# Pairwise feature tower: products in runs of eight units, one of them copied to SBUF by ScalarE and multiplied last

## The edit

Batches become eight units instead of four, but for the first sixteen units of the kernel; a stage's last batch has six. A batch is summed behind the sixth unit of the next (`LAG` 6, or the fourth where the next batch has four), so runs of eight units of products come between sums; `prod` gets fourteen buffers. In each run of seven units or more, the third unit (or the fourth, if the third mixes factors) has its `kp` copied by ScalarE to a buffer in SBUF, which frees the `kp` buffer. VectorE multiplies that unit from SBUF behind the other units of the run, so waits on `prod_done` go by its new order. Half of the transposes stand behind a sum, and half in the middle of a run.

```diff
-PROD_RING = 12
-LAG = 3
+PROD_RING = 14
+LAG = 6
-BATCH_UNITS = (4, 4, 4, 4)
+BATCH_UNITS = (8, 8)
+FIRST_BATCH_UNITS = (4, 4, 4, 4)
+SPILL_AT = 2
-            for n in BATCH_UNITS:
+            for n in BATCH_UNITS if c or st else FIRST_BATCH_UNITS:
+def runs():
+    out = [[]]
+    for u in range(UNITS):
+        out[-1].append(u)
+        if BATCH_OF[u] and u == summed_behind(BATCH_OF[u] - 1):
+            out.append([])
+    return out
+def spilled_units():
+    out = []
+    for run in runs()[1:-1]:
+        if len(run) >= 7:
+            out += [u for u in run[SPILL_AT:SPILL_AT + 2] if one_factor(u)][:1]
+    return out
+DVE_ORDER = [u for run in runs() for u in [u for u in run if u not in SPILLED] + [u for u in run if u in SPILLED]]
+DONE_AT = {u: i + 1 for i, u in enumerate(DVE_ORDER)}
-TRANSPOSE_AT = [0, 0, 0, 1, 2, 4, 7, 10, 13, 16, 19, 23, 27, 31, 35, 39, 43, 47, 51, 55, 59, 61, 65, 69, 73, 77, 81,
+TRANSPOSE_AT = [0, 0, 0, 1, 2, 4, 7, 10, 13, 16, 20, 22, 27, 30, 35, 38, 42, 46, 50, 54, 58, 62, 66, 68, 72, 76, 80,
...
+        spill_sb = sb("spill_sb", [P, 2, ROWS])
...
+            def spill(u):
+                i = SPILLED.index(u)
+                if i:
+                    act.wait_ge(prod_done, DONE_AT[SPILLED[i - 1]])
+                act.wait_ge(kp_done, u + 1)
+                nc.scalar.activation(spill_sb[:, :, :], kp[u % KP_RING][:, :, :], ACT.Copy).then_inc(spilled, 1)
...
                 for m in fours_at(u):
                     mix_copies(st, m)
+                if u in SPILLED:
+                    spill(u)
...
-            for u in range(UNITS):
+            summed = 0
+            for u in DVE_ORDER:
...
+                    columns = spill_sb if u in SPILLED else kp[u % KP_RING]
...
-                        kp[u % KP_RING][:, :, :].rearrange("p q (i n) -> p (q i) n", i=UNIT_SLOTS),
+                        columns[:, :, :].rearrange("p q (i n) -> p (q i) n", i=UNIT_SLOTS),
...
-                if u >= KP_RING:
-                    pe.wait_ge(prod_done, u - KP_RING + 1)
+                if u - KP_RING in SPILLED:
+                    pe.wait_ge(spilled, SPILLED.index(u - KP_RING) + 1)
+                elif u >= KP_RING:
+                    pe.wait_ge(prod_done, DONE_AT[u - KP_RING])
```

More of the change, by code:

```diff
@@ L161, in summed_behind, with one_factor, done_through @@
     return first + min(LAG, n) - 1
+def runs():
[5 more added lines that the diff above has]
+    return out
+def one_factor(u):
+    st = UNIT[u][0]
+    return len({factor_place(st, tile) for x in unit_slots(u) for tile in SLOT[x]}) == 1
+def spilled_units():
[4 more added lines that the diff above has]
+    return out
+SPILLED = spilled_units()
+DVE_ORDER = [u for run in runs() for u in [u for u in run if u not in SPILLED] + [u for u in run if u in SPILLED]]
+DONE_AT = {u: i + 1 for i, u in enumerate(DVE_ORDER)}
+def done_through(n):
+    return max(DONE_AT[u] for u in range(n))
 def chunk_end(st, c):
@@ L180, in mixed_free @@
               if tile[1][1] is not None and mixed_place(*tile[1]) in places]
-    return max(before) + 1 if before else 0
+    return done_through(max(before) + 1) if before else 0
 def gather_order():
@@ L207, in group_event @@
     return next(e for e, (s, first, n, raws) in enumerate(EVENT) if s == st and first <= k < first + n)
-TRANSPOSE_AT = [0, 0, 0, 1, 2, 4, 7, 10, 13, 16, 19, 23, 27, 31, 35, 39, 43, 47, 51, 55, 59, 61, 65, 69, 73, 77, 81,
-                85, 89, 93, 97, 101, 105, 109, 113, 117, 121, 123, 127, 131, 135, 139, 143, 147, 151, 155, 159, 163,
-                167, 171, 175, 179, 183, 185, 189, 193, 197, 201, 205, 209, 213, 217, 221, 225]
+TRANSPOSE_AT = [0, 0, 0, 1, 2, 4, 7, 10, 13, 16, 20, 22, 27, 30, 35, 38, 42, 46, 50, 54, 58, 62, 66, 68, 72, 76, 80,
+                84, 88, 92, 96, 100, 104, 108, 112, 116, 120, 124, 128, 130, 134, 138, 142, 146, 150, 154, 158, 162,
+                166, 170, 174, 178, 182, 186, 190, 192, 196, 200, 204, 208, 212, 216, 220, 224]
 assert len(TRANSPOSE_AT) == len(EVENT)
@@ L308, in pairwise_tower @@
         prod_done = sem("prod_done")
+        spilled = sem("spilled")
         reduced = sem("reduced")
@@ L413, in evacuate @@
                 if st >= 2 and k == 0:
-                    act.wait_ge(prod_done, unit_at(st - 1, 0))
+                    act.wait_ge(prod_done, done_through(unit_at(st - 1, 0)))
                 act.wait_ge(transposed, e + 1)
@@ L494, in _ @@
                 make_hot(i)
-            for u in range(UNITS):
+            summed = 0
+            for u in DVE_ORDER:
                 st, s = UNIT[u]
-                if u < PROD_RING and u % HOT_UNITS == 0:
+                if u < HOT_UNITS * len(LOOKUP) and u % HOT_UNITS == 0:
                     dve.wait_ge(transposed, group_event(0, LOOKUP[u // HOT_UNITS]) + 1)
@@ L501, in _ @@
                     add_dense(st - 1)
-                if u >= PROD_RING and BATCH_OF[u - PROD_RING] != BATCH_OF[u - PROD_RING - 1]:
-                    dve.wait_ge(reduced, BATCH_OF[u - PROD_RING] + 1)
+                if u >= PROD_RING and BATCH_OF[u - PROD_RING] >= summed:
+                    summed = BATCH_OF[u - PROD_RING] + 1
+                    dve.wait_ge(reduced, summed)
                 tiles = [tile for x in unit_slots(u) for tile in SLOT[x]]
@@ L507, in _ @@
                     place = factor_place(st, tiles[0])
-                    dve.wait_ge(kp_done, u + 1)
+                    if u in SPILLED:
+                        dve.wait_ge(spilled, SPILLED.index(u) + 1)
+                    else:
+                        dve.wait_ge(kp_done, u + 1)
+                    columns = spill_sb if u in SPILLED else kp[u % KP_RING]
                     nc.vector.tensor_tensor(
                         prod[:, u % PROD_RING, :, :].rearrange("p q (i n) -> p (q i) n", i=UNIT_SLOTS),
-                        kp[u % KP_RING][:, :, :].rearrange("p q (i n) -> p (q i) n", i=UNIT_SLOTS),
+                        columns[:, :, :].rearrange("p q (i n) -> p (q i) n", i=UNIT_SLOTS),
                         pair[:, place:place + 1, :].broadcast_to([P, 2 * UNIT_SLOTS, WIDTH]),
@@ L584, in reductions @@
                     pe.wait_ge(z_out, st * (FC - 1) + c)
-                pe.wait_ge(prod_done, first + n)
+                pe.wait_ge(prod_done, done_through(first + n))
                 for t, u, i, q in tiles:
@@ L599, in mlp_step @@
                 if i < KP_RING:
-                    pe.wait_ge(prod_done, UNITS + i - KP_RING + 1)
+                    pe.wait_ge(prod_done, DONE_AT[UNITS + i - KP_RING])
                 else:
```

## The computation

```python
e = jnp.stack([tbl_f[ids[:, f]] for f in range(32)], axis=1)   # 1024 x 32 x 64, float32
p, q = e[:, ROW], e[:, COL]                                    # the 496 pairs of fields
kp = jnp.einsum('bpj,ipj->bpi', p, kernel)                     # a 64x64 matrix for each pair
z = jnp.sum(kp * q, axis=-1)                                   # 1024 x 496
h = jnp.concatenate([z, dense_ctx], axis=1)
h = jnp.maximum(h @ W_top1 + b_top1, 0.0)                      # 512 -> 512
h = jnp.maximum(h @ W_top2 + b_top2, 0.0)                      # 512 -> 256
y = h @ W_top3                                                 # 256 -> 1
```

## Baseline

| | |
|---|---|
| median of three executions | 436.36 us |
| the profiled execution's own time, and its span | 436.6 us, 434.8 us |
| TensorE matmul busy | 427.4 us (98%) |
| of it products L572, sums L589, transposes L556 | 233.6, 120.3, 26.6 us |
| VectorE, ScalarE, GpSimd busy | 300.6 us (69%), 70.9 us (16%), 232.2 us (53%) |
| granted TensorE clock | 0.9 or more of full speed in every slice; mean 1.0 |
| the chain that ended last | TensorE 88%, GpSimd 7%, issue 2%, DMA 2% |

### Profiler output for the unedited kernel

One profiled execution on the slowest core, in us unless ns is written; L12 is line 12 of the kernel. 1 busy time (PEld: TensorE's weight loads), 2 busy tenths in 40 slices (PEclk: granted clock), 3 DMA queues, 4 the chain that ended last, 5 costly groups with the idle time before them and its releaser, 6 DMA issues.

```text
span 434.8 us, 10124 instructions
## 1 busy us (share of the span) xinstructions
PE 427.4 (98%) x4308; PEld 285.0 (66%) x4308; DVE 300.6 (69%) x300; ACT 70.9 (16%) x154; POOL 232.2 (53%) x249
## 2 busy tenths in 40 slices
PE   8989999999999999999999999999999999999997
PEld 6655676667667776666767776666667777754442
DVE  4767677787787777787787777787788778850000
ACT  1221111011211101112201110112111010101121
POOL 4777777777777666666766666667666000000000
PEclk9999999999999999999999999999999999999999
DMA  8555354441221111111211111111151000000000
GB/s 244 153 155 136 87 168 131 125 113 26 41 42 26 38 23 26 35 26 23 42 37 24 35 24 24 35 26 38 32 180 35 5 2 14 2 2 1 0 2 0
DMA packets 16513, 23.62 MB, mean 54 GB/s; under 512 B 5778, under 2 KB 9618, under 8 KB 16340
## 3 DMA queue, kind: packets, MB, share of 16 engines
q1 hardware_dynamic: 8080, 14.72, 11.1%
q0 software_dynamic: 7808, 8.01, 10.0%
q10 hardware_dynamic: 580, 0.23, 0.2%
HBM read 20.85 MB, written 0.00 MB: 48 GB/s over the span
## 4 chain that ended last, share of the span: by engine, by line
PE 88%; POOL 7%; issue 2%; DMA 2%; ACT 0%
PE kp L572 48%; PE z_ps L589 25%; POOL raw L399 7%; PE kp L610 6%; PE tr_ps L556 5%; PE kp L616 3%; DMA ids_sb<-in_ids 1%; DMA raw<-in_tbl,ids_sb 1%; PE kp L623 0%; ACT prod L461 0%
## 5 line engine op out<-in xcount | busy, mean ns | idle before, releaser
L509 DVE TENSOR_TENSOR prod<-kp,pair 128x1024 f32<-128x1024 f32 x224 | 260.1, 1218 | 81.4 <-PE kp L572 80.2
L399 POOL DMA_INDIRECT raw<-in_tbl,ids_sb x244 | 231.7, 949 | 104.0 <-issue 64.9
L572 PE MATMUL kp<-pair,k_sb 64*128 64x256 f32 x1984 | 233.6, 384 | 0.0
L572 PEld LDWEIGHTS kp<-pair,k_sb 64*128 64x128 f32 x1984 | 184.5, 186 | 34.9 <-DVE prod L509 7.0
L589 PE MATMUL z_ps<-prod,ones_sel 128*32 128x256 f32 x1984 | 120.3, 382 | 0.0
L589 PEld LDWEIGHTS z_ps<-prod,ones_sel 128*32 128x32 f32 x1984 | 58.0, 110 | 53.2 <-DVE prod L509 14.2
L417 ACT ACTIVATE pair<-tr_ps 128x256 f32<-128x256 f32 x63 | 24.2, 383 | 233.0 <-PE tr_ps L556 222.7
L556 PEld LDWEIGHTS tr_ps<-ident,raw 128*128 128x128 f32 x122 | 12.3, 140 | 28.0 <-issue 28.0
L519 DVE TENSOR_TENSOR prod<-kp,pair 128x512 f32<-128x512 f32 x48 | 30.0, 680 | 0.0
L556 PE MATMUL tr_ps<-ident,raw 128*128 128x128 f32 x122 | 26.6, 299 | 3.5 <-DMA raw<-in_tbl,ids_sb 3.5
L610 PE MATMUL kp<-z_sb,k_sb 128*128 128x512 f32 x64 | 28.0, 595 | 0.0
(11 more groups left out here) (15 smaller groups left out, 20.2 us busy)
## 6 DMA issues: line engine op xcount, KB each, us to landing
k_sb<-in_kd SPq DMA_DIRECT2D x14, 512.0 KB, 3.8
raw<-in_tbl,ids_sb POOLq DMA_INDIRECT x244
pair<-pair SPq DMA_DIRECT2D x32, 64.0 KB
k_sb<-in_small SPq DMA_DIRECT2D x6, 256.0 KB, 6.0
k_sb<-in_w SPq DMA_DIRECT2D x1, 1024.0 KB
hot_ids_sb<-in_hot_ids SPq DMA_DIRECT2D x3, 256.0 KB, 5.7
k_sb<-in_kd SPq DMA_DIRECT2D x3, 256.0 KB, 2.7
z_sb<-in_dense SPq DMA_DIRECT2D x1, 512.0 KB, 3.6
```

Of the source, the lines that this page charges most:

```text
L399: nc.gpsimd.indirect_dma_start(raw[:, r % RAW_RING, i, n, :], None, tables[f], bass.IndirectOffsetOnAxis(ap=ids_sb[:, 2 * b + i, f:f + 1], ...
L509: nc.vector.tensor_tensor(prod[:, u % PROD_RING, :, :].rearrange("p q (i n) -> p (q i) n", i=UNIT_SLOTS), kp[u % KP_RING][:, :, :].rearran ...
L572: last = nc.tensor.matmul(kp[u % KP_RING][:, q, i * WIDTH:(i + 1) * WIDTH], k_sb[rows, x, :], pair[rows, group_place(st, owner // 2), :], ...
```

## Timing with the edit

Change in run time: -0.37%.

The changed kernel takes 434.68 us (median of nine executions, 433.91 to 435.61) against 436.36 us before (nine, 435.89 to 437.21). The ratio is 0.9963, with a 95% interval from 0.9951 to 0.9974: faster by about 1.7 us. The forecast was 435.0 us, 432.8 to 437.3 us. The profiled execution has a span of 432.4 us, 2.4 us less than the one before. Of the seventeen executions of the kernel before that were taken beside the experiments (median 436.62 us), one, at 544.91 us with a mean granted clock of 0.754, is left out of the ratios.

A forecast was written before the change was run, and what follows sets the result against it. The prediction took TensorE to bound the kernel: 436.4 us, less 4.0 us saved between its blocks, plus 1.9 us lost at the start and 0.7 us of small new waits, gives 435.0 us; 432.8 to 437.3 us eight times in ten.

The forecast's parts named there:

- TensorE bounds the kernel, and VectorE waits for it: Whole kernel: TensorE runs products, sums and transposes back to back, so the change is worth what it saves between TensorE's blocks.
- A block of sums costs 0.09 us, so 30 fewer save 2.7 us: TensorE's sums: 64 blocks become 34, at 0.09 us for each block, saving 2.7 us.
- Product blocks hardly get fewer, since transposes split the runs: TensorE's products: a transpose in mid-run splits it, so some 73 blocks become 66, at 0.19 us each saving 1.3 us.
- At unit 7 TensorE transposes a group before the first sum instead of behind it, and so waits 1.9 us longer for the gather: Kernel start: the gather lands at 29.70 us regardless, TensorE's wait grows from 0.25 to about 2.1 us, giving back about 1.9 us.
- Later waits for gathers at the start come out even: Early units after unit 7: further waits on gathers roughly cancel, so nothing is added to the sum.
- Small new waits of 0.7 us: An allowance of 0.7 us, at no stated place, for small waits that the change newly causes.
- Three buffers and the copied unit cover VectorE's lag: Runs of eight: VectorE falls about 2.5 us behind, just covered, and catches up in the eight units of sums, 3.6 us.
- The forecast's 1.22 us of VectorE for a unit: Runs of products: VectorE needs 1.22 us for a unit, more than TensorE's 0.87 us, and so falls behind.
- A late copy as the way to no gain, with TensorE waiting 0.15 us in some 25 runs: ScalarE, working in order, copies late; TensorE waits for a product buffer, ending at 438.5 us; slower by over 0.2% had 0.20.

## Afterwards

### Why the time was near the forecast, and which steps of it failed

The main cause of the gain, 434.68 us against 436.36 us, is that TensorE changes less often between kinds of work: 64 blocks of sums, each an unbroken row of sum instructions, became 34, and 72 blocks of products 66. The kernel before with batches of two, so with 115 more blocks and the same work, took 455.97 us against 436.62 us, 0.17 us for a block. By the starts of blocks of different length (16, 32 and 64 sum instructions take 1.00, 1.87 and 3.60 us; 8, 16 and 32 product instructions 1.06, 1.93 and 3.65 us), 0.135 us is the price of a block of sums and 0.20 us of one of products, and they give 19.1 us for that kernel. For the change they give 5.25 us saved, of which about 3 us are lost again at the start and in waits for VectorE.

The Trainium skill, in "TensorEngine Tiling (Array Packing)", section "Key Properties", says that a change of the tiling mode drains TensorE. The trace agrees in so far as each change between products on 64 rows and sums of 128 rows by 32 columns costs time, 0.135 us for a block of sums and 0.20 us for one of products; no run here tells a drain from another fixed cost.

- **TensorE bounds the kernel, and VectorE waits for it: held.** TensorE's busy share is 98% before and after, and TensorE's part of the chain that ended last rose from 88% to 93%.
- **A block of sums costs 0.09 us, so 30 fewer save 2.7 us: the size missed.** It is 0.135 us, so 4.05 us. The forecast took 16 sum instructions in the middle of the timeline for a block, but the view had been cut there: they were the end of a block of 32 that began at 198.85 us. A whole block of 16 takes 1.00 us, not 0.97 us, and one of 32 takes 1.87 us, not 1.85 us.
- **Product blocks hardly get fewer, since transposes split the runs: held.** 72 became 66, 1.2 us saved where 1.3 us was forecast.
- **At unit 7 TensorE transposes a group before the first sum instead of behind it, and so waits 1.9 us longer for the gather: held for the wait alone, 2.25 us instead of 0.25 us.** That the clock would fall was not foreseen. Behind the wait the granted clock was 0.50 for about 3.4 us, and work that takes 2.9 us took 4.6 us. The kernel before has executions with a lower mean clock too (nine of sixteen beside the experiments), so this loss is not the change's alone.
- **Later waits for gathers at the start come out even: failed.** The waits of 1.05 and 0.61 us at units 10 and 19 of the kernel before are gone, 1.66 us that the forecast did not count. By the two profiles the 1.6 us of low clock took nearly all of it: TensorE came later to gathers that had landed by then. So the clock's fall changed the end little. Three executions of the changed kernel with a mean granted clock of 1.0 took 433.9 to 434.6 us, and those at 0.996 took 434.5 to 435.6 us.
- **Small new waits of 0.7 us: too small.** They are 1.6 us. A run that no transpose splits waits 0.24 us at its fifth unit, because VectorE is still reading the second unit's buffer, and the copy of the third frees only the buffer that the sixth needs; where a transpose stands behind five units instead of four, the wait is 0.25 to 0.31 us. In the three unsplit runs this eats the 0.20 us that the missing block boundary would give.
- **Three buffers and the copied unit cover VectorE's lag: held but for those small waits.** With the runs of eight and without the copy the kernel took 447.3 us; the weight loads of the products then waited 21.3 us for VectorE between 60 us and the MLP, with the copy 2.5 us. The forecast's 1.22 us of VectorE for a unit is the length of one instruction; back to back they take 1.16 us (260.1 us busy for 224), so the lag is a little smaller than it said.
- **A late copy as the way to no gain, with TensorE waiting 0.15 us in some 25 runs: did not occur.** The copy takes 1.03 us (forecast 1.2 us), and ScalarE was waiting for the product in all 26 of them. The forecast's own sum for it, 25 x 0.15 us on top of 435.0 us, is 438.8 us and not the 438.5 us that it gives.

So saved time (4.0 us forecast, 5.25 us measured) and lost time (2.6 us against 3.1 us by the profile) were both too low, and the errors partly cancel. That the end lies 0.3 us from the forecast is in part luck.

What the start gives back is partly open. With the first three sums moved back to where they stood before, the first of them ahead of the transpose at unit 7, the kernel took 434.62 us, the same: in its profile the wait is at another gather, 3.05 us at unit 10. With the whole first stage in its old order it took 433.65 us. The start seems to cost about 1 us, but the intervals of the ratio to the kernel before (0.9899 to 0.9952, and 0.9951 to 0.9974 for the full change) touch. The two kernels also differ by execution: with a mean granted clock of 1.0 the old first stage took 432.4 to 433.8 us against 433.9 to 434.6 us, and with about 0.996 mostly 435.6 to 436.3 us against 434.5 to 435.6 us.

### What to carry to other kernels

Price a change of TensorE's work by start to start of blocks of at least two lengths, and see that each block lies whole in the view. Longer runs pay by that fixed price only if the engine behind keeps up over one run, not on the average: here a 1.03 us copy by ScalarE, which was busy for 16% of the span before, one in eight units, decided between 447.3 and 434.7 us. Where an outside pace limits, as the gathers do at the start, look whether a wait that is removed comes back at the next arrival: here 2.25 us at unit 7 became 0.44 us there and 3.05 us at unit 10.

### What the runs showed of the hardware that was not expected

- TensorE idle for 2.25 us was followed by a granted clock of 0.50, and so were waits of 2.97 and 3.05 us in two other kernels. Idle for 1.58 us, in the kernel before, it was not: the stretch behind that wait has 1.00, and so has the one behind 2.13 us of idle time with batches of two. That the length of the wait decides it is not shown. The Trainium skill, in "TensorE: Matmul & The Clock Gate", section "What's actually happening", gives two levels, 1.2 and 2.4 GHz; the trace agrees, with 0.50 and 1.00.
- VectorE takes the same time from SBUF as from PSUM for this product: 1215 ns against 1219 ns. The copy makes nothing faster for VectorE; it only frees the buffer sooner.
- The group of gathers for the transpose at unit 10, its last one issued at 31.0 to 31.2 us, landed at 34.0 us in the kernel before and at 35.5 us with the first three sums or the first stage as before. In the two late ones a 512 KB load of pair matrices was issued 0.3 to 0.5 us earlier, at 31.6 and 31.7 us against 32.1 us; that it is the cause is not shown.
